# TensorE's order within an attention step: joined products with v, maxima tiles in threes

**Profiler page.** How to read it: one execution, slowest core, us unless ns; L and a number is a source line. 1 busy time by engine, 2 the same in 40 slices (tenths; PEclk the granted TensorE clock), 3 DMA queues, 4 the chain that set the end, 5 groups by cost and what they waited for, 6 DMA issues and landing times. The chain is left out here.

```text
span 3916.7 us, 63077 instructions
## 1 busy us (share of the span) xinstructions
PE 3584.3 (92%) x19257; PEld 1323.4 (34%) x19257; DVE 2589.4 (66%) x3962; ACT 2149.1 (55%) x2499; POOL 1666.2 (43%) x817
## 2 busy tenths in 40 slices
PE   5979996999999999999999999997887999989999
PEld 3434442222222222222222222222443444434444
DVE  6766675766766677666766767665775444467776
ACT  4542222565656566565656666664664555556664
POOL 0000001566767677667766777766763111100000
PEclk8989997999999999999999999999998999989999
DMA  5764545113231322313131322222885444566562
GB/s 198 231 196 161 177 161 149 40 54 80 56 80 55 80 70 69 80 55 81 56 80 54 81 65 71 72 66 64 290 287 208 180 195 182 198 256 247 206 252 109
DMA packets 221226, 517.95 MB, mean 132 GB/s; under 512 B 38284, under 2 KB 72332, under 8 KB 194192
## 3 DMA queue, kind: packets, MB, share of 16 engines
q1 hardware_dynamic: 188724, 414.03, 32.9%
q10 hardware_dynamic: 32256, 100.67, 6.6%
HBM read 276.58 MB, written 186.14 MB: 118 GB/s over the span
## 5 line engine op out<-in xcount | busy, mean ns | idle before, releaser
L752 DVE TENSOR_REDUCE p_half_max<-p_scores 128x1 f32<-128x512 f32 x2096 | 1383.4, 688 | 606.0 <-PE p_scores L868 581.0
L716 POOL TENSOR_TENSOR p_pair_sum<-p_probT 128x1024 f32<-128x1024 f32 x512 | 1205.1, 2357 | 635.0 <-ACT p_probT L840 635.0
L840 ACT ACTIVATE p_probT<-p_scoresT 128x1024 f32<-128x1024 f32 x1024 | 1023.8, 1025 | 524.8 <-PE p_scoresT L888 275.7
L868 PE MATMUL p_scores<-p_kq 96*128 96x512 f16 x2096 | 782.6, 393 | 40.4 <-DMA p_kq<-p_hi_lo 19.6
L888 PE MATMUL p_scoresT<-p_kq 106*128 106x512 f16 x2048 | 658.1, 387 | 98.7 <-issue 62.5
L898 PE MATMUL p_acc<-p_probT,p_v 128*32 128x512 f32 x4112 | 556.5, 614 | 0.0
L868 PEld LDWEIGHTS p_scores<-p_kq 96*128 96x128 f16 x2096 | 183.2, 97 | 893.6 <-DVE p_half_max L752 751.9
L1316 PE MATMUL p_acc<-p_hi,all_win 128*128 128x512 f16 x1024 | 389.9, 381 | 11.9 <-POOL p_lo L1221 11.9
L1316 PE MATMUL p_acc<-p_lo,all_win 128*128 128x512 f16 x1024 | 389.9, 381 | 0.0
L1267 DVE TENSOR_REDUCE p_high<-p_g 128x1 f32<-128x2048 f32 x64 | 146.3, 2286 | 246.9 <-ACT p_g L1298 246.9
L888 PEld LDWEIGHTS p_scoresT<-p_kq 106*128 106x128 f16 x2048 | 198.1, 99 | 287.4 <-issue 80.0
(11 more groups left out here) (183 smaller groups left out, 3925.4 us busy)
## 6 DMA issues: line engine op xcount, KB each, us to landing
h_s<-p_g SPq DMA_DIRECT2D x64, 1024.0 KB, 3.9
p_h<-h_s SPq DMA_DIRECT2D x64, 1024.0 KB, 8.2
p_kq<-p_hi_lo SPq DMA_DIRECT2D x396, 128.0 KB, 2.4
p_x<-x SPq DMA_DIRECT2D x35, 1024.0 KB, 8.2
p_ctx<-ctxT SPq DMA_DIRECT2D x33, 1024.0 KB, 5.4
p_oT<-oT_s SPq DMA_DIRECT2D x36, 512.0 KB, 4.7
p_raw<-kT_s SPq DMA_DIRECT2D x34, 512.0 KB, 4.6
p_raw<-qT_s SPq DMA_DIRECT2D x34, 512.0 KB, 5.6
```

The source lines that it names most:

```text
L716: pool.tensor_tensor(pair_sum[:, p % 2, j:j + 2, :], probT[:, p % 2, j:j + 2, 0, :], probT[:, p % 2, j:j + 2, 1, :], ALU.add).then_inc(s_p ...
L752: dve.tensor_reduce(half_max[:, par, j * 4 + n // 2, n % 2:n % 2 + 1], scores[:, u % 2, :], axis=AX.X, op=ALU.max, negate=True).then_inc(s ...
L840: act.activation(probT[:, p % 2, j, :, :], scoresT[:, j % 2, :, :], ACT.Exp).then_inc(s_exp, 1)
L868: pe.matmul(scores[:, u % 2, :], kq[par][0:QK, 1, j, (t % 2 * 4 + qt) * P:(t % 2 * 4 + qt + 1) * P], kq[par][0:QK, 0, j, half * CH:(half + ...
```

**Starting point.**

- time, median of 3 runs (lowest to highest): 3894.09 us (3872.99 to 3903.49)
- the profiled execution, its own time: 3918.67 us
- its span in the profile: 3916.7 us
- TensorE busy (PE): 3584.3 us, 92% of the span
- VectorE busy (DVE): 2589.4 us, 66%
- ScalarE busy (ACT): 2149.1 us, 55%
- GpSimd busy (POOL): 1666.2 us, 43%
- mean granted TensorE clock: 0.963

**Task.**

```python
x = x + xattn(layernorm(x), ctx, ctx, ...)
# in xattn, for 16 heads of width 32, S = 1024:
logits = jnp.einsum('bhqd,bhkd->bhqk', qh, kh) / jnp.sqrt(32.)
tril = jnp.tril(jnp.ones((S, S)))
logits = logits + jnp.log(tril * 1e-09 + 1e-09)
attn = jax.nn.softmax(logits, axis=-1)
out = jnp.einsum('bhqk,bhkd->bhqd', attn, vh)
...
x = x + ffn(layernorm(x), W_in, b_in, W_out, b_out)   # int8 weights, int16 activations
```

**Modification.** In each step the two runs of products with v stand side by side (in step 2 with the turning of the maxima between them). Maxima tiles 1, 2 and 3 now follow one another before that run, and tiles 5, 6 and 7 before the sums. The turning of the maxima in step 2 comes after tile 3, where it was after tile 1, and the counts of VectorE, SyncE and `use` follow. ScalarE copies the sums out one exponential later.

```diff

@@ -568,7 +568,7 @@
 
         def use(t, p, n):
 
-            return FIRST + t * USES + p * 8 + n + (p == 3 or p == 2 and n >= 2)
+            return FIRST + t * USES + p * 8 + n + (p == 3 or p == 2 and n >= 4)
 
         def wait_apart(eng, sem, count):
 
@@ -651,7 +651,7 @@
                     if t == 3:
                         store_oT(i, 0, blk + 2)
                     if not (last and t == NB - 1):
-                        load_max_rows(blk + 1, i * (NB * USES) + (use(t, 2, 2) + 2), (t + 1) % NB // 2, (t + 1) % 2)
+                        load_max_rows(blk + 1, i * (NB * USES) + (use(t, 2, 4) + 2), (t + 1) % NB // 2, (t + 1) % 2)
                     store_recips(blk)
                     load_recips(blk)
                 if not last:
@@ -788,8 +788,8 @@
                             if p == 2 and n == 0:
                                 combine(base, use(t, 2, 0), (t + 1) % 2)
                             maxima(base, use(t, p, n), (t + (p < 2)) % 2, (p + 2) % 4, n)
-                            if p == 2 and n == 1:
-                                split_max_rows(base, use(t, 2, 1) + 1, blk + 1)
+                            if p == 2 and n == 3:
+                                split_max_rows(base, use(t, 2, 3) + 1, blk + 1)
                             if p == 2 and n == 5:
                                 reciprocals(blk)
             reciprocals(TURNS * NB)
@@ -840,7 +840,7 @@
                             act.activation(probT[:, p % 2, j, :, :], scoresT[:, j % 2, :, :], ACT.Exp).then_inc(s_exp, 1)
                             if step == 1:
                                 evacuate_pv(blk, t)
-                            if step == 2:
+                            if step == 3:
                                 evacuate_sums(blk)
                             if t % 2 == 1 and j == 1:
                                 n, q = i * 2 + (2 + t // 2), t // 2
@@ -937,27 +937,27 @@
                         tile(0)
                         make_scoresT(blk, t, p, 1)
                         tile(1)
-                        pe.wait_ge(s_exp, blk * 16 + (p * 4 + 2))
+                        tile(2)
+                        tile(3)
                         if p == 1:
                             pe.wait_ge(s_raw, blk * 2 + 1)
                             if t % 2 == 0:
                                 pe.wait_ge(s_v[t // 2], i * 16 + 16)
+                        pe.wait_ge(s_exp, blk * 16 + (p * 4 + 2))
                         pv(v_par, last_p, 0)
                         if p == 2:
-                            turn_maxima(base, use(t, p, 1) + 1, blk + 1)
-                        tile(2)
+                            turn_maxima(base, use(t, p, 3) + 1, blk + 1)
+                        pv(v_par, last_p, 1).then_inc(s_pv, 1)
                         make_scoresT(blk, t, p, 2)
-                        tile(3)
-                        pv(v_par, last_p, 1).then_inc(s_pv, 1)
                         tile(4)
                         make_scoresT(blk, t, p, 3)
                         tile(5)
+                        tile(6)
+                        tile(7)
                         pe.wait_ge(s_pre, blk * 16 + (p * 4 + 8))
                         if p == 1:
                             pe.wait_ge(s_raw, blk * 2 + 2)
                         sums(last_p).then_inc(s_sum, 1)
-                        tile(6)
-                        tile(7)
             pe.wait_ge(s_exp, TURNS * NB * 16 + 2)
             pv(1, 3, 0)
             pv(1, 3, 1).then_inc(s_pv, 1)
```

**Effect.** Change in run time: +4.7%.

The kernel became slower: 4080.87 us (median of 4 runs, 4049.15 to 4097.11) against 3898.79 us before, a ratio of 1.0468 with a 95% interval of 1.0386 to 1.0551. That is 182 us more. The profiled execution took 4074.50 us, with a span of 4072.5 us.

A forecast was written before the change was run, and what follows sets the result against it. The prediction took TensorE's chain in a step, set by the two scores banks, as the bound: +1.46 us less the savings, mean near +0.95 over 256 steps, about +240 us, giving 4,135 us, range 4,070 to 4,185.

The forecast's parts named there:

- TensorE's chain within a step sets the time: Attention stage, about 2,030 us: TensorE busy 376 of 400 us, VectorE 276; the change counts by what it adds to TensorE's chain.
- The idle time of the threes: Second to fourth maxima tile of each half: 1.17 us round trip, 0.44 filled, 0.73 idle twice a step, +1.46 us.
- an old wait: First maxima tile of a step in the old order: about 0.3 us without the diagonal, 0.15 with it, taken off.
- What joining the products saves: Products with v in each step: one entry and exit of a run taken off, counted as 0.2 us.
- The loss of a wait for a late exponential in step 1: One step in four: TensorE loses this wait as the last products with v end earlier, an estimated 0.3 us there.
- the loop's wraps stay as they are: Loop wraps of the attention stage: predicted to stay unchanged, as were the other stages.

**Why the forecast was nearly right, and which term was mis-sized.**

The main cause: of the change's parts (the products with v joined, the maxima tiles in rows of three, the later copy of the sums), the maxima tiles in threes cost the time, and they cost it by the round trip of two scores banks. A bank is free again 1.17 us after its tile starts, and the tile between takes TensorE 0.22 us, so in a row of three the last stands 1.17 us behind the first instead of 0.44. With the tiles spread out again and all else of the change kept, the kernel took 3874 us (0.9949 of before, where the full change is at 1.0468). With the threes and nothing else it took 4266 us (1.0915). Shortening the reduction by 0.27 us (it left out half of its columns), TensorE's order unchanged, moved the third tile forward by 0.27 and shortened the step by 0.54 us.

The forecast was 4,135 us (4,070 to 4,185), and the measured median of 4,081 lies near the lower end. Point by point, with the four steps of a block numbered from 0; the causal diagonal lies in steps 0 and 1 of a turn's even blocks and in 2 and 3 of its odd ones, and a step without it is called plain:

- That TensorE's chain within a step sets the time, and not the amount of VectorE's work: right. VectorE is busy for 276 of 400 us of the attention stage before and 250 after, and yet TensorE waits for it. The Trainium skill ("Perfetto Trace Analysis", Optimizing Tensor Performance, Matmuls) says that independent groups of matmuls should rotate through different PSUM banks so that evacuation overlaps the next matmuls. The trace agrees and adds the size: two banks in rotation are enough only while other products fill the 1.17 us between a tile and the next but one.
- The idle time of the threes, 0.73 us twice in a step, less an old wait of 0.3 or 0.15 us: right. Steps of the plain kind went from 7.08 to 8.02 (+0.94, where +0.96 was worked out) and on the diagonal from 7.44 to 8.49 or 8.50 (+1.05 or 1.06, where +1.1 was).
- What joining the products saves, counted as 0.2 us a step: about right. With the tiles in threes, a plain step is 8.26 us with the products apart and 8.02 with them together, 0.24 less. In the traces, a run of these products starts 0.32 us after the tile before it, where another tile would start after 0.22, and the next matmul starts 1.00 us after the start of each of the two runs, but 1.85 us after that of the joined one: 0.10 saved at the entry and 0.15 at the exit.
- The loss of a wait for a late exponential in step 1, estimated at 0.3 us: the mechanism was right, the size was too small, and this is the term of the sum that was mis-sized. Against the growth of the other diagonal steps (+1.05), step 1 of the even blocks grew by 0.66 only, so 0.39 came back; against the plain ones (+0.94), step 1 of the odd blocks did not grow at all (8.02 and 8.02), so 0.94 came back. That is 0.67 on average and 43 us in 64 steps, instead of 19. The forecast also named the wrong half of the reason: it put this to the earlier end of the products with v alone. With only the join the odd step fell from 8.02 to 7.54 us, with only the later copy of the sums also to 7.54, and with both (tiles spread) to 7.15. In the even blocks the later copy does nearly all of it (7.83 to 7.44; the join alone, 7.78). That later copy is a one-line part of the change which the sum left out. On its own it brought the kernel to 3870 us (0.9894 of before), of which its steps account for 28 us.
- The steps with the turning of the maxima (step 2) were not costed apart. They grew by 0.72 and 0.97 us, 10 us less in all than their plain and diagonal neighbours.
- That the loop's wraps stay as they are: not so in the profiled executions. The wrapping step took on average 13.65 us before and 11.53 after, so 6.21 and 3.03 us more than the same step elsewhere (7.44 and 8.49). Over 15 wraps, the profile after is 48 us better for that, more than any other term missed. The forecast gave no reason for putting this at nothing. In the trace after, the first seven wraps average 13.66 us, and instruction queue q8 moves packets at each of them; the last eight average 9.65, and it moves none. With the same order and each reduction reading half of its columns, it moves none at one wrap of 15, and that one takes 8.76 us, the others 12.2 to 15.5. In the six other traces it moves packets at every wrap, and none takes under 10.7 us. So a wrap is short where these packets are missing. Why they go missing is not shown; that the new order brings it is not shown either, as the run with half reductions has the same order and still 5.4 us a wrap.

Adding up the profiled executions: the steps bring +203 us, the wraps -48, together +155, and the spans differ by 155.8. The forecast's +240 was too high by the late exponentials (24 us), the steps with the turning (10 us) and small roundings of the step (3 us), and in the profile by the wraps. The medians of the runs differ by 182 us; how the wraps went in the executions that were not profiled is not known.

**What to carry to other kernels.**

When tiles rotate through few banks, find the round trip of one bank in the trace (here 1.17 us from a tile's start to the next tile that could use its bank) and lay other work of that length between a tile and the one that takes its bank next. Putting like with like saves a switch (0.24 us here for the two runs of products) and is worth it only where no buffer has to come free inside the row. On an in-order engine, look at what stands behind an instruction that waits: ScalarE's copy held an exponential back that TensorE needed, and one position later it took 28 us (0.7%) from the steps. With the tiles spread out again, VectorE's wait for a transfer held reductions back in the same way and cost 15 us.

**What the runs showed of the hardware.**

- Leaving a run of the products with v costs a little, once a run: from its start to the next matmul, a run of eight records takes 1.00 us and one of sixteen 1.85 (2027.83 to 2029.68), which is 0.15 less than two runs of eight.
- A reduction from PSUM took 688 ns for 512 columns and 421 ns for 256, which leaves about 0.15 us that does not depend on the columns (an estimate from these two sizes).
- Steps within a turn repeat to 0.01 us in the kernels before and after, but the wrap of the loop varies from 9.40 to 15.1 us within one execution of the kernel after and from 10.7 to 15.6 before. Fifteen of them account for tens of microseconds, the order of the differences between executions of one kernel (4,049 to 4,097 us after). In eight traces of 15 wraps each, all nine wraps at which queue q8 moved no instruction packet took 8.76 to 11.17 us, and the 111 others 10.7 us or more.
